# A two-layer graph network: the last gated turn in an order of its own, second half in quarters, residual joined transposed

## What was changed

Turn 47, the last, leaves the common turn function and gets its own on TensorE, ScalarE and VectorE.

- TensorE runs neighbours and update of the first half, then neighbours of the second half in two parts around the first half's reset gate, then the first half's candidate; only then the second half's update and reset gate. It transposes the first half's result back, and runs the second half's candidate in four pieces of 256 nodes and one output block each (48 matmuls of 256 columns for 24 of 512), each followed by its own activation and state update, with the transposes of each quarter behind it.
- The residual is loaded transposed into `last_sum` early in the turn (eight DMAs, ahead of the loads for batch 6), and joined there: `last_sum = x + h - 0.5 (1+tz) h`, so that behind the candidate only two VectorE operations are left (three before, and the addition of rows), whose result is already the sum that is normalized.
- Statistics are taken straight from the transposed result in PSUM. The first half is one group, the two quarters of the second half are one each. The scaling goes from VectorE to ScalarE, as `rstd * y - mean * rstd`, for batch 7 and for batch 6.
- ScalarE's part of the output DMAs stands, as before, behind all its other work.

The diff, without declarations and the parameters that let a stage run for one output alone:

```diff
...
+    kept = shared.elu[:, :, :].rearrange("p a f -> p (a f)")
...
+    last_sum = flat(rows).rearrange("p (k n) -> p k n", k=KC)
...
+    FINAL = 2 * STEPS * (BATCHES // 2) - 1
+    PIECES = [(h, o) for h in range(2) for o in range(KC)]
...
-        def load_last():
+        def load_last(n):
+            sp.wait_ge(h_lo_ready, 4 * n + 4)
             saved(BATCHES - 1)
-            for m in range(NT):
-                sp.dma_start(last_rows[:, m, :], last_in[m // 2, m % 2]).then_inc(last_loaded, 16)
+            src = x1_turned[BATCHES - 1].rearrange("(j a) (k i) t b -> k i a j (t b)", a=SUB, i=ROWS)
+            for i in range(ROWS):
+                for k in range(KC):
+                    sp.dma_start(last_sum[SUB * i:SUB * (i + 1), k, :].rearrange("a (j n) -> a j n", j=ROWS), src[k, i]).then_inc(last_loaded, 16)
...
+            if n == FINAL:
+                load_last(n)
...
-            if last:
-                load_last()
...
-        for c in range(HALVES):
-            tiles = slice(4 * c, 4 * c + 4)
-            pool.wait_ge(y_var, BATCHES + c)
+        for done, tiles in enumerate((slice(0, 4), slice(4, 6), slice(6, 8))):
+            pool.wait_ge(y_var, BATCHES + done)
             nc.gpsimd.tensor_tensor(rstd[:, tiles], var_eps[:, tiles], minus_half[:, tiles], ALU.pow).then_inc(y_rstd, 1)
...
-            def turn_back(c):
+            def turn_back(q, done):
+                pe.wait_ge(last_y, done)
                 for k in range(KC):
-                    pe.wait_ge(hT_ready, 4 * (TURNS * PAIRS - 1) + 2 * c + k + 1)
-                    for q in (2 * c, 2 * c + 1):
-                        for u in range(2):
-                            last = nc.tensor.transpose(lower[q][:, u * FEAT + k * P:u * FEAT + (k + 1) * P],
-                                                       hT[1][:, k, chunk(2 * q + u)], ident[:, :])
+                    for u in range(2):
+                        last = nc.tensor.transpose(upper[q][:, u * FEAT + k * P:u * FEAT + (k + 1) * P],
+                                                   hT[1][:, k, chunk(2 * q + u)], ident[:, :])
                 last.then_inc(turned_back, 1)
...
+            def final_turn(pair, j):
+                n = TURNS * pair + j
+                step, s = divmod(j, 2)
+                pe.wait_ge(h_lo_ready, 4 * n + 4)
+                neighbours(n, 0)
+                update(n, pair, step, s, 0)
+                neighbours(n, 1, (0,))
+                reset_gate(n, 0)
+                neighbours(n, 1, (1,))
+                candidate_neighbours(0)
+                candidate_reset(n, 0)
+                update(n, pair, step, s, 1)
+                reset_gate(n, 1)
+                for q in range(2):
+                    turn_back(q, KC)
+                pe.wait_ge(cand_ready, 4 * n + 2)
+                for h, o in PIECES:
+                    gate(lower[2 * h + o][:, strip(0)], weights(W5, o, aT_hi, aT_lo, half_strip(1, h)), True, False)
+                pe.wait_ge(reset_lo_ready, 4 * n + 4)
+                for h, o in PIECES:
+                    gate(lower[2 * h + o][:, strip(0)], weights(U5, o, reset_hi, reset_lo, strip(h)), False, True).then_inc(cand_done, 1)
+                for h in range(2):
+                    turn_back(2 + h, KC + KC * (h + 1))
...
-            for j in range(1, TURNS):
+            for j in range(1, TURNS - 1):
                 turn(PAIRS - 1, j)
-            for c in range(HALVES):
-                pe.wait_ge(cand_ready, 4 * (TURNS * PAIRS - 1) + 2 * c + 2)
-                turn_back(c)
+            final_turn(PAIRS - 1, TURNS - 1)
         def turn_adjacency():
...
+        def scale_rows(dst, src, t):
+            return nc.scalar.activation(dst, src, ACT.Identity, bias=shift[:, t:t + 1], scale=rstd[:, t:t + 1])
+        def result_scale(b, tiles):
+            act.wait_ge(y_shift, 1)
+            for t in tiles:
+                last = scale_rows(result[:, t, :], result[:, t, :], t)
+            return last
+        def last_candidate(n):
+            for done, (h, o) in enumerate(PIECES):
+                act.wait_ge(cand_done, 4 * n + 2 + done + 1)
+                act.wait_ge(last_y, o + 1)
+                nc.scalar.activation(cand[:, o, strip(h)], lower[2 * h + o][:, strip(0)], ACT.Tanh, bias=bias[:, 2, o:o + 1]).then_inc(last_cand, 1)
+        def last_scale(q, done):
+            act.wait_ge(y_shift, done)
+            for t in (2 * q, 2 * q + 1):
+                last = scale_rows(landing[:, t, :], upper[q][:, (t - 2 * q) * FEAT:(t - 2 * q + 1) * FEAT], t)
+            last.then_inc(y_normal, 1)
+        def final_turn(n):
+            neighbours_hi(n, 0)
+            update(n, 0)
+            neighbours_hi(n, 1, (0,))
+            reset_gate(n, 0)
+            reset_parts(n, 0)
+            neighbours_hi(n, 1, (1,))
+            candidate(n, 0)
+            update(n, 1, (0,))
+            result_scale(BATCHES - 2, range(0, 4))
+            update(n, 1, (1,))
+            result_scale(BATCHES - 2, range(4, 8)).then_inc(y_normal, 1)
+            reset_gate(n, 1)
+            reset_parts(n, 1)
+            last_candidate(n)
+            last_scale(0, 2)
+            last_scale(1, 2)
+            last_scale(2, 3)
+            last_scale(3, 4)
+        for n in range(1, FINAL):
+            turn(*divmod(n, TURNS))
+        final_turn(FINAL)
         for j in range(ROWS):
             act.wait_ge(y_normal, BATCHES + j)
             for t in range(2, ROWS):
                 act.dma_start(last_out[j, t], landing[SUB * t:SUB * (t + 1), 2 * j:2 * j + 2, :]).then_inc(last_stored, 16)
...
-        def last_norm(c):
-            b, tiles = BATCHES - 1, slice(4 * c, 4 * c + 4)
-            for q in (2 * c, 2 * c + 1):
-                dve.wait_ge(turned_back, c + 1)
-                dve.wait_ge(last_loaded, 16 * NT)
-                nc.vector.tensor_tensor(landing[:, quarter(q), :], lower[q][:, :].rearrange("p (t f) -> p t f", t=2),
-                                        last_rows[:, quarter(q), :], ALU.add).then_inc(y_ready, 1)
-            for q in (2 * c, 2 * c + 1):
-                dve.wait_ge(y_ready, 4 * b + q + 1)
+        def last_join():
+            dve.wait_ge(last_loaded, 16 * NT)
+            dve.wait_ge(hT_ready, 4 * FINAL)
+            for c in range(HALVES):
+                for o in range(KC):
+                    nc.vector.tensor_tensor(last_sum[:, o, half(c)], last_sum[:, o, half(c)], hT[1][:, o, half(c)], ALU.add).then_inc(last_joined, 1)
+        def last_keep(n, c, o):
+            q = 2 * c + o
+            dve.wait_ge(z_ready, 4 * n + q + 1)
+            if q:
+                dve.wait_ge(last_kept, q)
+            nc.vector.scalar_tensor_tensor(out=kept, in0=z_tanh[:, o, half(c)], scalar=1.0, in1=hT[1][:, o, half(c)],
+                                           op0=ALU.add, op1=ALU.mult).then_inc(last_product, 1)
+            dve.wait_ge(last_product, q + 1)
+            dve.wait_ge(last_joined, q + 1)
+            nc.vector.scalar_tensor_tensor(out=last_sum[:, o, half(c)], in0=kept, scalar=-0.5, in1=last_sum[:, o, half(c)],
+                                           op0=ALU.mult, op1=ALU.add).then_inc(last_kept, 1)
+        def last_state(o, cols, own_cols, done, kept_by):
+            nc.vector.scalar_tensor_tensor(out=cand[:, o, own_cols], in0=z_tanh[:, o, cols], scalar=1.0, in1=cand[:, o, own_cols],
+                                           op0=ALU.add, op1=ALU.mult).then_inc(last_scaled, 1)
+            dve.wait_ge(last_scaled, done + 1)
+            dve.wait_ge(last_kept, kept_by)
+            nc.vector.scalar_tensor_tensor(out=hT[1][:, o, cols], in0=cand[:, o, own_cols], scalar=0.5, in1=last_sum[:, o, cols],
+                                           op0=ALU.mult, op1=ALU.add).then_inc(last_y, 1)
+        def last_norm(quarters, done):
+            b = BATCHES - 1
+            tiles = slice(2 * quarters[0], 2 * quarters[-1] + 2)
+            if done == 0:
+                dve.wait_ge(y_normal, b)
+            for q in quarters:
+                dve.wait_ge(turned_back, q + 1)
                 for t in (2 * q, 2 * q + 1):
-                    last = nc.vector.bn_stats(stats[:, t, :], landing[:, t, :])
+                    last = nc.vector.bn_stats(stats[:, t, :], upper[q][:, (t - 2 * q) * FEAT:(t - 2 * q + 1) * FEAT])
                 last.then_inc(y_stats, 1)
-            dve.wait_ge(y_stats, 4 * b + 2 * c + 2)
-            for t in range(4 * c, 4 * c + 4):
-                last = nc.vector.bn_aggr(moments[:, t, :], stats[:, t, :])
+            dve.wait_ge(y_stats, 4 * b + quarters[-1] + 1)
+            for q in quarters:
+                for t in (2 * q, 2 * q + 1):
+                    last = nc.vector.bn_aggr(moments[:, t, :], stats[:, t, :])
             last.then_inc(y_moments, 1)
-            dve.wait_ge(y_moments, b + c + 1)
+            dve.wait_ge(y_moments, b + done + 1)
```

(86 more changed lines are left out.)

## What the kernel has to compute

```python
h = x
for _ in range(3):
    a_in = einsum('nm,bmd->bnd', adj, h); a_out = a_in          # both matrices are adj
    av = concatenate([a_in, a_out], axis=-1)
    z  = sigmoid(lin(av, w3_w, w3_b) + lin(h, u3_w, u3_b))
    r  = sigmoid(lin(av, w4_w, w4_b) + lin(h, u3_w, u3_b))
    hv = tanh(lin(av, w5_w, w5_b) + lin(r * h, u5_w, u5_b))
    h  = (1 - z) * h + z * hv
out = layernorm(x + h)                                           # over the features of a node
```

## The kernel as it stood

| | |
|---|---|
| time, median of 3 (lowest to highest) | 1461.07 us (1460.89 to 1461.43) |
| profiled execution: time, span | 1461.3 us, 1459.4 us |
| TensorE busy, mean granted clock | 97%, 0.988 |
| chain of waits over the whole span | PE 89%, DVE 7%, ACT 2% |
| chain of waits, last 55 us: products of 128x512 in a row | 60 in 14.00 us (0.23 us each) |
| the same chain: state update, each of its VectorE operations of 128x512 | 0.61 to 0.70 us |
| ACTIVATE (tanh) of 128x512, mean | 0.69 us |
| landing of a 64 KB output DMA after its issue, median | 1.8 us (SyncE's), 2.0 us (ScalarE's) |

### Profiler output for the unedited kernel

How to read it: one execution, slowest core, us unless ns; L and a number is a source line. 1 busy time by engine, 2 the same in 40 slices (tenths; PEclk the granted TensorE clock), 3 DMA queues, 4 the chain that set the end, 5 groups by cost and what they waited for, 6 DMA issues and landing times.

```text
span 1459.4 us, 19829 instructions
## 1 busy us (share of the span) xinstructions
PE 1413.4 (97%) x7301; PEld 1186.7 (81%) x7301; DVE 1020.5 (70%) x2116; ACT 756.3 (52%) x1287; POOL 46.6 (3%) x45
## 2 busy tenths in 40 slices
PE   4899999999999999999999999999999999999995
PEld 3899999999877777877777787777778777778774
DVE  4699977777737666677766677776667777544566
ACT  3798899998834344433444443344444333444422
POOL 0000000000000000000000000000000000000000
PEclk8899999999999999999999999999999999999998
DMA  6121311101251322424332342432234252001222
GB/s 216 30 73 44 102 58 52 52 38 37 87 130 37 80 73 72 116 59 144 94 76 69 79 116 58 145 87 76 70 87 116 58 145 58 12 18 29 58 54 63
DMA packets 110273, 111.96 MB, mean 77 GB/s; under 512 B 35936, under 2 KB 98144, under 8 KB 108256
## 3 DMA queue, kind: packets, MB, share of 16 engines
q1 hardware_dynamic: 109536, 110.15, 26.9%
q10 hardware_dynamic: 640, 0.52, 0.1%
HBM read 55.06 MB, written 31.46 MB: 59 GB/s over the span
## 4 chain that ended last, share of the span: by engine, by line
PE 89%; DVE 7%; ACT 2%; issue 1%; DMA 1%; POOL 0%; SPq 0%; POOLq 0%; DVEq 0%; ACTq 0%
PE upper L1065 28%; PE lower L1047 25%; PE lower L1065 18%; PE upper L362 9%; PE upper L323 4%; PE lower L335 3%; PE lower L343 1%; DVE logits L563 1%; DVE logits L557 1%; PE upper L304 1%; DMA x_in<-in_x_dram 1%; ACT pT_hi L462 0%; DVE adjT_hi L548 0%; ACT logits L445 0%; DVE late_rows L625 0%
## 5 line engine op out<-in xcount | busy, mean ns | idle before, releaser
L1047 PE MATMUL lower<-adjT_hi,state_hi 128*128 128x512 f32 x768 | 303.6, 395 | 1.7 <-issue 1.7
L1047 PE MATMUL lower<-adjT_hi,state_lo 128*128 128x512 f32 x768 | 303.7, 395 | 0.0
L1340 DVE SCALAR_TENSOR_TENSOR reset<-reset,adj_rows 128x512 f32<-128x512 f32 x96 | 66.4, 692 | 168.7 <-ACT reset L1202 168.7
L1047 PEld LDWEIGHTS lower<-adjT_hi,state_hi 128*128 128x128 f32 x768 | 144.2, 188 | 37.6 <-issue 2.0
L1047 PEld LDWEIGHTS lower<-adjT_hi,state_lo 128*128 128x128 f32 x768 | 144.2, 188 | 35.7
L1166 ACT ACTIVATE aT_hi<-lower 128x512 fp32r<-128x512 f32 x96 | 57.2, 596 | 210.9 <-PE lower L1047 210.9
L1065 PE MATMUL upper<-aT_lo,gate_hi 128*128 128x512 f32 x384 | 151.8, 395 | 0.0
L1065 PE MATMUL upper<-aT_hi,gate_hi 128*128 128x512 f32 x384 | 151.7, 395 | 0.0
L1065 PE MATMUL upper<-aT_hi,gate_lo 128*128 128x512 f32 x384 | 151.7, 395 | 0.0
L1221 ACT ACTIVATE cand<-lower,bias 128x512 f32<-128x512 f32 x96 | 66.1, 689 | 138.0 <-DVE adj_rows L1359 103.9
L1192 ACT ACTIVATE adj_rows<-upper,bias 128x512 f32<-128x512 f32 x96 | 66.1, 689 | 133.2 <-PE upper L1065 130.3
(11 more groups left out here) (141 smaller groups left out, 3228.5 us busy)
## 6 DMA issues: line engine op xcount, KB each, us to landing
state_rows<-late_rows SPq DMA_DIRECT2D x256, 64.0 KB, 2.0
state_rows<-x_rows SPq DMA_DIRECT2D x8, 1024.0 KB, 7.3
adj_rows<-x_turned_rows SPq DMA_DIRECT2D x64, 128.0 KB, 3.4
x_in<-in_x_dram SPq DMA_DIRECT2D x7, 1024.0 KB, 5.3
x_rows<-x_rows SPq DMA_DIRECT2D x7, 1024.0 KB, 5.6
adj_rows<-late_rows SPq DMA_DIRECT2D x112, 64.0 KB, 2.0
out_dram<-x_rows SPq DMA_DIRECT2D x7, 1024.0 KB, 4.5
mixed_rows<-mixed SPq DMA_DIRECT2D x12, 512.0 KB, 2.7
```

The costliest lines, as they stand in the source:

```text
L1047: last = nc.tensor.matmul(lower[q][:, :], w, m, start=(i == 0), stop=(i == len(prods) - 1))
L1340: nc.vector.scalar_tensor_tensor(out=reset[:, o, :], in0=reset[:, o, :], scalar=1.0, in1=hT[s][:, o, half(c)], op0=ALU.add, op1=ALU.mult). ...
```

## A guess before measuring

In the last turn TensorE was to set the pace until its gate products end, then a serial VectorE and GpSimd chain; 3.3 - 8.1 + 2.0 = -2.8 us, with 0.6 left for hand-overs -2.2: 1458.9 us, range 1456.8 to 1461.3.

## Measured

Change in run time: -0.18%.

| | before | changed |
|---|---|---|
| median of 20 runs (lowest to highest), us | 1461.05 (1459.64 to 1462.37) | 1458.27 (1457.14 to 1460.15) |
| ratio (95% interval) | | 0.9982 (0.9975 to 0.9989) |
| profiled execution: time, span, us | 1461.3, 1459.4 | 1457.66, 1455.9 |

The changed kernel is 0.18% faster, 2.8 us, clear of the measurement's uncertainty and just inside the band of 0.2%. The two traces differ by 3.5 us in span, of which 0.56 us lies ahead of the last turn: its first product starts at 1398.38 us before and at 1397.82 us after. Products overlap in the rows, so one counts here as ended when the next could start, 0.23 us after its own start for 512 columns and 0.12 us for 256; a wait counted so is 0.16 us longer than the idle time in the row's brackets.

A forecast was written before the change was run, and what follows sets the result against it.

The forecast's parts named there:

- Last product 3.3 us later: TensorE, last turn: work added ahead of the last product moves its end from 1441.4 to near 1444.7 us.
- the stall ahead of the first half's update: TensorE has six state products before it needs the remainders VectorE delivers at 1408.7 us: about 1.3 us of standing still.
- The first half's transposes: On TensorE, now ahead of the second half's candidate: add 1.2 us, twice the 0.60 us of four.
- The wait for the update's activation: ScalarE scales batch 6 between two update activations, which was estimated to hold TensorE 0.4 us.
- half-wide products: TensorE's products of half width in the last turn: perhaps 0.4 us added ahead of the last product.
- From last product to last scaling, 6.1 us instead of 14.2: Chain behind TensorE's last product, estimated with sizes halved for quarters: 6.1 us together, so 8.1 us fall away.
- activation and state update: First part of the chain behind the last product, estimated from earlier sizes halved for quarters: 1.7 us.
- The statistics of both quarters: Part of the chain behind the last product, statistics of two quarters: 2.2 us.
- the power: Part of the chain behind the last product, between statistics and shift and scaling: 1.15 us.
- The issues give back 2.0 us: ScalarE's eight output issues, 3.8 us plus landing, follow its last scaling whole instead of half beside it: about 2.0 us more.
- The 0.6 us left for hand-overs: Allowance for hand-overs among five engines in short steps, turning the sum of -2.8 us into -2.2.
- The way to a slower kernel: The new stall lowers TensorE's granted clock to 0.51; 5 us of products at half speed give about 1464 us; slower 0.06.

## Review

### Why the prediction was right, and where its steps were off

The time was forecast at 1458.9 us with a range of 1456.8 to 1461.3 and "within 0.2%" as the likeliest outcome; it is 1458.27 us, 0.18% faster.

**The main cause.** In the kernel before, VectorE works almost without a pause from TensorE's last product to the last scaling: it is busy for 4.86 of 5 us in both windows between 1445 and 1455 us. The second of them reads (busy us of TensorE, its weight load, VectorE, ScalarE, GpSimd; granted clock; DMA share; GB/s)

```profile
1450.00:1455.00 5.00, 0.00 (x0) 0.00 (x0) 4.86 (x18) 0.00 (x0) 2.11 (x2) 0.50 0.13 33
```

The change takes operations out of VectorE's queue behind that product. The largest part that a run undid alone is two of the four operations per piece that build state plus residual; they go by making `x + h - 0.5 (1+tz) h` ahead of the candidate. With those two put back for the second half alone the kernel took 1462.74 us, 4.5 us more than the changed kernel and 1.8 more than the kernel before. That one part carries more than the whole gain of 2.8 us. The quarters add some: with the second half in one group it took 1459.21 us, 0.9 us more. The order named first in the title costs: with the order of the common turn put back the kernel took 1456.81 us, 1.5 us less than the changed one. The scaling on ScalarE is worth nothing by itself: with batch 7 scaled on VectorE it took 1457.82 us. Each run undid one part alone, so their sizes need not add up.

**Last product 3.3 us later: right, 3.07.** Its largest term, the stall ahead of the first half's update, was put at 1.3 us and measured 1.54: TensorE's arrival was taken from the start of the second half's first neighbours' product and one product added, 0.23 us too late. With twelve state products ahead of that wait instead of six the kernel took 1456.35 us, and in its trace last product and output both came 1.4 us earlier: the stall goes to the end undiminished. The first half's transposes cost 0.79 us instead of 1.2: the 0.60 us of four, taken twice, counts the end of a row of transposes, which overlaps with what follows (eight last 1.03 us here, and the next product starts 0.24 us before they end). The wait for the update's activation was put at 0.4 and is 0.37. The rest of the 3.07, 0.37 us, was put at 0.4 for half-wide products, the right size for a wrong reason: in a row these start 0.117 us apart, half of the 0.233 of the full ones. It lies at the pauses: the second product after one starts about 0.1 us late (1408.56 after 1408.22), four times in the changed kernel's turn and once in the turn before.

**From last product to last scaling, 6.1 us instead of 14.2: right in mechanism, 6.55.** The mis-sized term is activation and state update, put at 1.7 us and measured at 2.23 (1443.92 to 1446.15). It was sized as the chain of the last piece alone, but VectorE is the limit there too: it takes the first half's statistics until 1442.9 and then four pieces in a row, and the last piece's activation was ready at 1444.59, 0.67 us before VectorE came to it. Nor does half the width halve an operation: the state update's take 0.69 us on 512 nodes and 0.42 on 256. The Trainium skill, page "VectorE: DVE Perf Modes", section on the TRN2 errata, states (N + 151) / 0.96 ns for an addition of two fp32 tensors of N elements per partition, measured there at 512 and 2048; an estimate by it is 691 ns for 512 and 424 ns for 256. The difference of two tensors that opens a state update agrees, with 0.68 us on 512 nodes in the kernel before and 0.42 us on 256 in the run with the two operations put back. The statistics of both quarters took 2.30 us (put at 2.2), shift and scaling 1.21 (1.05), and the power, 0.81 with its hand-overs, less than the 1.15.

**The issues give back 2.0 us: right in sign, 1.68, by a mechanism that was partly missed.** The prediction had ScalarE's eight issues begin after its last scaling and take 3.8 us, as before. They began at 1449.46, 1.0 us before that scaling ended: ScalarE's queue goes on issuing while its last activations run. But they took 4.66 us, as one of the eight took 1.28 us; the other seven took 0.43 to 0.46 each, as before. That the two misses, 1.0 and 0.9 us, nearly cancelled is luck. With four of them moved ahead of the third quarter's scaling the kernel took 1457.17 us, so some 1.1 to 1.4 us of this term could have been kept. The Trainium skill, page "DMA: Bandwidth & Descriptors", section "Rules for kernel authors", says of spreading DMAs over several engines that "it only saves sequencer issue time". In the kernel before, two queues issued eight each side by side in 3.67 and 3.80 us, so issue time was saved there too. In the changed kernel ScalarE's issues are what ends last, followed by one landing.

**The 0.6 us left for hand-overs did not show up.** The sum of the three terms was -2.8 us and the turn became 2.94 us shorter in the traces (3.07 - 7.69 + 1.68), the medians 2.78. The forecast of -2.2 was off by that allowance; that the misses within the three terms (3.07 for 3.3, 7.69 for 8.1, 1.68 for 2.0) cancelled is luck.

**The way to a slower kernel did not happen.** The prediction named a lower clock: that the new stall would bring the granted clock down to 0.51 and cost some 5 us. The window from 1405 to 1410 us, in which TensorE worked 3.62 of 5 us, has a granted clock of 1.00. The clock fell behind the last product, where eight transposes are left (0.76 from 1445 to 1450 us, and 0.51 there in the kernel before).

Three limits: the intervals of most runs overlap that of the changed kernel, so differences of 1 to 2 us rest on medians and one trace each, which agree in sign and nearly in size; the run with the two operations put back stands clear of it. No run put the first half's state update and statistics back behind the last product, or its statistics back from PSUM to SBUF, so what these parts gave is not known. What made single issues long was not tried.

### What to carry to other kernels

At the end of a program, list what the engine behind the last product still has to do, and make ahead of it every partial sum that does not need that product; here this alone was worth more than the whole gain. Do not reorder the bottleneck engine for the sake of the tail unless the trace shows that the early results have no other room: ask what the moved stage waits for, and give it other products to run meanwhile. Count the issues of the last DMAs as work of their queue, and place each right behind the data it writes. Read them one by one: a mean over eight hid that a single issue was long.

### What the runs showed of the hardware that was not expected

- An issue of a 64 KB output DMA took 0.32 to 0.47 us in all traces (eight in 3.67 and 3.80 us on the two queues of the kernel before), except for single ones of 1.09 to 2.03 us in the changed kernel and in all six runs. Each of these coincides with a 16 KB transfer on the queue of instructions, and where both queues were issuing then, one issue on each was long (1.25 and 1.29 us with ScalarE's first issues moved ahead). In the kernel before, that transfer starts 2.8 us ahead of the first issue. That it is the cause was not tested.
- The last two powers of 128x2 elements on GpSimd took 0.69 us each, and 24 earlier ones of the same shape in the same trace 1.07 us; those of 128x4 took 1.0 to 1.24 us. The shape alone does not set this time; what else does is open.
- Behind the last product the same four transposes took 0.66 us, and 1.11 us in the run with the operations put back, at 1451.03, when TensorE had idled 2.84 us; the granted clock of the window from 1450 to 1455 us there is 0.50.
